# Attention scores from two float32r parts of queries and keys, two heads stacked in the two row halves of TensorE's array

## The diff under test

- q and k are cut in two float32r parts (a rounded one and the rest of it), not three bfloat16 parts. The products high x high, high x low and low x high give 3 x 16 = 48 rows; with the mask row 49, with two rows for the maximum 51. Bytes stored and loaded per head stay nearly the same.
- A buffer of 128 rows holds one head in rows 0 to 50 and another in rows 64 to 114. The matmuls take their operands from one of the two halves, and heads alternate between the halves in the order of the scores and in the order of the pieces for the maximum.
- Pieces of the maximum have an even width (402 keys in place of 401; the last one begins earlier and overlaps).
- The projection drops the second cut: ScalarE makes the first part, VectorE the second, and GpSimd does nothing. The maxima are cut by ScalarE (first part) and VectorE (second part) in place of four GpSimd operations.
- Work on the exponentials, the weighing of values, the number of pieces (5120) and of score matmuls (4544) stays.

```diff
-PARTS = 3
-Q_PART = (0, 1, 2, 0, 1, 0)
-K_PART = (0, 0, 0, 1, 1, 2)
+PARTS = 2
+Q_PART = (0, 0, 1)
+K_PART = (0, 1, 0)
+HALVES = 2
+HALF_ROWS = P // HALVES
+HP = HG // HALVES
...
+def half_rows(stacked, e, lo, hi, n):
+    return stacked[HALF_ROWS * e + lo:HALF_ROWS * e + hi, :, 0:n].bitcast(F32)
...
 def load_block(sp, stacked, source, part, c, g, n, signal):
-    sp.dma_start(stacked[DH * c:DH * (c + 1), :, 0:n],
-                 source[part[c], g * HG * DH:(g + 1) * HG * DH, 0:n].rearrange("(h d) t -> d h t", d=DH)
-                 ).then_inc(signal.sem, 16)
+    heads = source[part[c], g * HG * DH:(g + 1) * HG * DH, 0:n].rearrange("(i e d) t -> e d i t", d=DH, e=HALVES)
+    for e in range(HALVES):
+        sp.dma_start(half_rows(stacked, e, DH * c, DH * (c + 1), n), heads[e]).then_inc(signal.sem, 16)
...
-        parts = sb("parts", [P, R, PARTS, CH], BF16)
+        parts = sb("parts", [P, R, PARTS, CH], F32R)
...
-                nc.vector.tensor_tensor(rest[:, f % R, 0:n], final[:, f % R, 0:n], parts[:, f % R, 0, 0:n],
-                                        ALU.subtract).then_inc(s_r.sem, 1)
+                nc.vector.tensor_tensor(parts[:, f % R, 1, 0:n], final[:, f % R, 0:n],
+                                        parts[:, f % R, 0, 0:n].bitcast(F32), ALU.subtract).then_inc(s_sp.sem, 1)
...
-            def second_part(f):
...
-        @block.gpsimd
-        def _(pool):
-            for f in split:
...
-                nc.gpsimd.tensor_tensor(parts[:, f % R, 2, 0:n], rest[:, f % R, 0:n], parts[:, f % R, 1, 0:n],
-                                        ALU.subtract).then_inc(s_sp.sem, 1)
...
-def piece_width(nk):
-    return -(-nk // -(-nk // CH))
+def piece_keys(nk):
+    n = -(-nk // CH)
+    width = -(-nk // n)
+    width += width % 2
+    return [(min(i * width, nk - width), width) for i in range(n)]
...
-        for key in range(0, nk, width):
-            out.append(((it, key, min(width, nk - key)), bank))
-            bank = (bank + 1) % 3
+        for part, (key, width) in enumerate(piece_keys(nk)):
+            for e in range(HALVES):
+                out.append(((it, part, e), bank))
+                bank = (bank + 1) % 3
...
-        kst = [first_operands[0], sb("kst", [P, HG, T], BF16)]
-        qst = [first_operands[1], sb("qst", [P, HG, T], BF16)]
+        kst = [first_operands[0], sb("kst", [P, HP, T], F32R)]
+        qst = [first_operands[1], sb("qst", [P, HP, T], F32R)]
...
+                        low = HALF_ROWS * e
                         last = pe.matmul(mxp[:, b, 0:n],
-                                         qst[par][0:MAX_ROW, h, c * CH + qt * P:c * CH + (qt + 1) * P],
-                                         kst[par][0:MAX_ROW, h, key:key + n], start=True, stop=True)
+                                         qst[par][low:low + MAX_ROW, h, c * CH + qt * P:c * CH + (qt + 1) * P],
+                                         kst[par][low:low + MAX_ROW, h, key:key + n], start=True, stop=True)
...
-                        last = pe.matmul(scores[0:r, j, :], kst[par][0:KROWS, j, s * P:s * P + r],
-                                         qst[par][0:KROWS, j, c * CH:(c + 1) * CH], start=True, stop=True)
+                        low = HALF_ROWS * (j % HALVES)
+                        last = pe.matmul(scores[0:r, j, :],
+                                         kst[par][low:low + KROWS, j // HALVES, s * P:s * P + r],
+                                         qst[par][low:low + KROWS, j // HALVES, c * CH:(c + 1) * CH],
+                                         start=True, stop=True)
...
+            def first_part(turn_at, n):
+                act.wait_ge(s_mt.sem, s_mt.at(turn_at))
+                act.wait_ge(s_mo.sem, s_mo.at(16 * n))
+                nc.scalar.copy(mparts[:, 0, :], neg[:, :]).then_inc(s_m1.sem, 1)
...
+                        if s == TURN_STEP and u < UB - 2:
+                            first_part(taken_before(U) + TURN_AT + 1, U + 1)
...
+                def leave_rest():
+                    dve.wait_ge(s_m1.sem, s_m1.at(next_unit + 1))
+                    nc.vector.tensor_tensor(mparts[:, 1, :], neg[:, :], mparts[:, 0, :].bitcast(F32), ALU.subtract
+                                            ).then_inc(s_ms.sem, 1)
...
-            def cut_max(turn_at, n):
...
-        m.q_parts = dram("q_parts", (PARTS, D, T), BF16)
-        m.k_parts = dram("k_parts", (PARTS, D, T), BF16)
+        m.q_parts = dram("q_parts", (PARTS, D, T), F32)
+        m.k_parts = dram("k_parts", (PARTS, D, T), F32)
```

More of the change, by code:

```diff
@@ L37 @@
 KROWS = MAX_ROW + PARTS
-KQ = 16 * 2 * len(Q_PART)
-NCONST = 16 * 3
+KQ = 16 * 2 * HALVES * len(Q_PART)
+NCONST = 16 * 3 * HALVES
 CREDIT = 8
@@ L104, in setup_phase @@
         as_f = sb("as_f", [P, NS2])
-        mask_bias = sb("mask_bias", [1, NS2], BF16)
-        const = sb("const", [1, 2, T], BF16)
+        mask_bias = sb("mask_bias", [1, NS2], F32R)
+        const = sb("const", [1, 2, T], F32R)
         left = sb("left", [P, 1])
@@ L154, in _ @@
             nc.gpsimd.memset(ones[:, :], 1.0).then_inc(s_ones.sem, 1)
-            nc.gpsimd.memset(const[:, 0, :], 0.0).then_inc(s_const.sem, 1)
-            nc.gpsimd.memset(const[:, 1, :], 1.0).then_inc(s_const.sem, 1)
+            nc.gpsimd.memset(const[:, 0, :].bitcast(F32), 0.0).then_inc(s_const.sem, 1)
+            nc.gpsimd.memset(const[:, 1, :].bitcast(F32), 1.0).then_inc(s_const.sem, 1)
         @block.scalar
@@ L426, in load_constant_rows @@
     mask = m.mask_row if masked else m.const_rows
[L427 to L431, removed]
+    for e in range(HALVES):
+        for dst, src in ((half_rows(kst, e, MASK_ROW, MAX_ROW, nk), mask[0:1, 0:nk]),
+                         (half_rows(qst, e, MASK_ROW, MAX_ROW, T), m.const_rows[1:2, :]),
+                         (half_rows(kst, e, MAX_ROW, KROWS, nk), m.const_rows[1:KROWS - MASK_ROW, 0:nk])):
+            rows, n = src.shape
+            sp.dma_start(dst, src.unsqueeze(1).broadcast_to([rows, HP, n])).then_inc(signal.sem, 16)
 def projection_phase(nc, m, nload, feature_jobs, token_jobs, rope, operands=None):
-    s_w, s_pr, s_tk, s_rot, s_rv, s_f2, s_p1, s_r, s_p2, s_sp, s_d = (
+    s_w, s_pr, s_tk, s_rot, s_rv, s_f2, s_p1, s_sp, s_d = (
         m.sig[n] for n in ("weights", "proj_ready", "proj_taken", "rot_ready", "rot_taken",
-                           "feat_final", "part1", "rest", "part2", "parts_ready", "dve"))
+                           "feat_final", "part1", "parts_ready", "dve"))
     s_slot = [m.sig[f"stored{i}"] for i in range(4)]
@@ L527, in take_feature @@
                     engine.wait_ge(s_p1.sem, s_p1.at(f - R + 1))
-                    engine.wait_ge(s_r.sem, s_r.at(f - R + 1))
+                    engine.wait_ge(s_sp.sem, s_sp.at(f - R + 1))
             if rope:
@@ L596, in first_part @@
                 nc.scalar.copy(parts[:, f % R, 0, 0:n], final[:, f % R, 0:n]).then_inc(s_p1.sem, 1)
-            def second_part(f):
[L599 to L604, removed]
+            lag = 2 if rope else 0
+            for i in range(NF + lag):
                 if rope and i < NF:
                     take_feature(act, i)
[L607 to L610, removed]
-        @block.gpsimd
-        def _(pool):
-            for f in split:
-                n = feature_jobs[f][2]
-                pool.wait_ge(s_p2.sem, s_p2.at(f + 1))
-                nc.gpsimd.tensor_tensor(parts[:, f % R, 2, 0:n], rest[:, f % R, 0:n], parts[:, f % R, 1, 0:n],
-                                        ALU.subtract).then_inc(s_sp.sem, 1)
+                if stored and 0 <= i - lag < NF:
+                    first_part(i - lag)
     s_w.advance(16 * nload)
@@ L626, in projection_phase @@
     if stored:
-        for s in (s_p1, s_r, s_p2, s_sp):
+        for s in (s_p1, s_sp):
             s.advance(NF)
@@ L630, in projection_phase @@
             s_slot[r].advance(16 * len(range(r, NF, R)))
-def piece_width(nk):
-    return -(-nk // -(-nk // CH))
+def piece_keys(nk):
[3 more added lines that the diff above has]
+    return [(min(i * width, nk - width), width) for i in range(n)]
 def max_pieces(nk, items, bank, turn_after):
     out = []
-    width = piece_width(nk)
     for it in items:
-        for key in range(0, nk, width):
-            out.append(((it, key, min(width, nk - key)), bank))
-            bank = (bank + 1) % 3
-            if len(out) == turn_after:
-                out.append(("turn", bank))
+        for part, (key, width) in enumerate(piece_keys(nk)):
+            for e in range(HALVES):
+                out.append(((it, part, e), bank))
                 bank = (bank + 1) % 3
+                if len(out) == turn_after:
+                    out.append(("turn", bank))
+                    bank = (bank + 1) % 3
     return out, bank
@@ L671, in attention_phase @@
     items = HG * (CH // P)
-    NP = -(-nk // CH)
-    LEAD = 4
-    this = [(0, q) for q in range(LEAD, items)]
+    QT = CH // P
+    keys = piece_keys(nk)
+    NP = len(keys)
+    NPAIR = items // HALVES
```

(81 more changed lines are left out.)

46 lines of the change are left out of this document (14 added, 32 removed).

## What the kernel has to compute

```python
# for each of 16 heads, head size 16
scores = jnp.einsum('bqhd,bkhd->bhqk', q, k) * scale      # 2048 queries x 2048 or 1601 keys
w      = jax.nn.softmax(scores, axis=-1)
out    = jnp.einsum('bhqk,bkhd->bqhd', w, v)
x      = x + out.reshape(B, L, 256) @ proj
```

## Where the time went without the edit

| what | us | share of the span |
|---|---|---|
| device time, median of 3 runs | 5024.15 | |
| span of the profiled execution | 5027.5 | |
| TensorE matmul busy | 4569.4 | 91% |
| TensorE weight load busy | 1830.3 | 36% |
| VectorE busy | 3460.4 | 69% |
| ScalarE busy | 2678.6 | 53% |
| GpSimd busy | 429.3 | 9% |
| VectorE, reduces of the maximum (L901), 5120 of them | 2824.8 | 56% |
| ScalarE, exponentials (L876), 2272 of them | 2208.1 | 44% |
| mean granted TensorE clock | 0.945 of full | |

### Profiler output for the unedited kernel

How to read it: one execution, slowest core, us unless ns; L and a number is a source line. 1 busy time by engine, 2 the same in 40 slices (tenths; PEclk the granted TensorE clock), 3 DMA queues, 4 the chain that set the end, 5 groups by cost and what they waited for, 6 DMA issues and landing times. The chain is left out here.

```text
span 5027.5 us, 77556 instructions
## 1 busy us (share of the span) xinstructions
PE 4569.4 (91%) x23704; PEld 1830.3 (36%) x23704; DVE 3460.4 (69%) x6617; ACT 2678.6 (53%) x3086; POOL 429.3 (9%) x665
## 2 busy tenths in 40 slices
PE   5899899879989888998988989979989987998988
PEld 3322222333323373332334446622222233332337
DVE  6888788478878557887842202478868846887854
ACT  3466566536656544665642211236656653665663
POOL 1100000010000012000010000020000013000012
PEclk9899999989999998999999999989999997999999
DMA  5301200041120004101000010040220004011001
GB/s 165 46 6 22 27 2 2 30 88 13 13 25 2 21 14 89 24 3 24 2 11 0 0 49 0 23 89 2 27 27 2 2 5 95 8 24 25 2 5 35
DMA packets 82876, 131.76 MB, mean 26 GB/s; under 512 B 15409, under 2 KB 60210, under 8 KB 81919
## 3 DMA queue, kind: packets, MB, share of 16 engines
q1 hardware_dynamic: 78448, 122.27, 13.2%
q10 hardware_dynamic: 3982, 3.80, 0.2%
HBM read 93.54 MB, written 32.50 MB: 25 GB/s over the span
## 5 line engine op out<-in xcount | busy, mean ns | idle before, releaser
L901 DVE TENSOR_REDUCE at_mpart<-at_mxp 128x1 f32<-128x401 f32 (+2 forms) x5120 | 2824.8, 613 | 615.0 <-PE at_mxp L776 605.4
L876 ACT ACTIVATE at_probs<-at_scores 128x1024 f32<-128x1024 f32 (+1 forms) x2272 | 2208.1, 1021 | 1040.6 <-PE at_scores L819 1036.7
L803 PE MATMUL at_acc<-at_probs,at_vst 128*32 128x512 f32 (+1 forms) x9088 | 1216.8, 608 | 2.5 <-ACT at_probs L876 2.5
L776 PE MATMUL at_mxp<-k_first,q_first 97*128 97x401 bf16 (+2 forms) x2560 | 925.9, 373 | 124.2 <-PEq L449 112.0
L819 PE MATMUL at_scores<-q_first,k_first 100*128 100x512 bf16 (+1 forms) x2272 | 848.8, 388 | 114.9 <-issue 112.9
L776 PE MATMUL at_mxp<-at_kst,at_qst 97*128 97x401 bf16 (+2 forms) x2560 | 904.7, 356 | 0.7 <-issue 0.7
L819 PE MATMUL at_scores<-at_qst,at_kst 100*128 100x512 bf16 (+1 forms) x2272 | 817.9, 390 | 45.6 <-DMA at_qst<-m_scratch 26.6
L776 PEld LDWEIGHTS at_mxp<-k_first,q_first 97*128 97x128 bf16 x2560 | 250.6, 99 | 793.9 <-DVE at_mpart L901 527.5
L776 PEld LDWEIGHTS at_mxp<-at_kst,at_qst 97*128 97x128 bf16 x2560 | 245.7, 97 | 655.5 <-DVE at_mpart L901 502.7
L819 PEld LDWEIGHTS at_scores<-q_first,k_first 100*128 100x128 bf16 (+1 forms) x2272 | 227.4, 100 | 386.4 <-issue 160.8
L819 PEld LDWEIGHTS at_scores<-at_qst,at_kst 100*128 100x128 bf16 (+1 forms) x2272 | 215.9, 100 | 391.9 <-ACT at_probs L876 145.8
(11 more groups left out here) (199 smaller groups left out, 3332.4 us busy)
## 6 DMA issues: line engine op xcount, KB each, us to landing
q_parts<-pj_parts SPq DMA_DIRECT2D x40, 384.0 KB, 4.5
q_first<-q_parts SPq DMA_DIRECT2D x60, 256.0 KB, 8.8
at_qst<-q_parts SPq DMA_DIRECT2D x60, 256.0 KB, 14.8
k_parts<-pj_parts SPq DMA_DIRECT2D x34, 384.0 KB, 4.0
k_first<-k_parts SPq DMA_DIRECT2D x36, 200.1 KB, 6.2
at_kst<-k_parts SPq DMA_DIRECT2D x36, 200.1 KB, 12.1
k_first<-k_parts SPq DMA_DIRECT2D x24, 256.0 KB, 7.7
at_kst<-k_parts SPq DMA_DIRECT2D x24, 256.0 KB, 14.4
```

The costliest lines, as they stand in the source:

```text
L776: last = pe.matmul(mxp[:, b, 0:n], qst[par][0:MAX_ROW, h, c * CH + qt * P:c * CH + (qt + 1) * P], kst[par][0:MAX_ROW, h, key:key + n], sta ...
L803: last = pe.matmul(acc[32 * j:32 * j + 2 * DH, :], vst[0:r, par, s, j, :], probs[0:r, s % 2, j, :], start=(s == 0), stop=(s == KT - 1))
L876: nc.scalar.activation(probs[0:r, s % 2, 2 * half:2 * half + 2, :], scores[0:r, 2 * half:2 * half + 2, :], ACT.Exp, scale=1.0 / DH ** 0.5) ...
L901: nc.vector.reduce_max(mpart[:, (slot + which) % 2, item, part:part + 1], mxp[:, b, 0:n], AX).then_inc(s_mt.sem, 1)
```

## On the chip

Run time went up by 5.4%.

The changed kernel takes 5289.93 us (median of 4 runs, 5285.37 to 5316.39), the kernel before 5024.78 us (4 runs). The ratio is 1.054, 95% interval 1.051 to 1.056: 265 us slower, where 250 us less was forecast. The profiled execution of the changed kernel spans 5285.6 us.

The account below looks back on a forecast made before the run. TensorE was taken to set the pace, VectorE close behind. Some 1065 steps with pieces at 0.22 us each make 235 us, steps without pieces and the cut some 15 us: 5024 - 250 = 4775 us, range 4680 to 4940 us.

Parts of the forecast that it names:

- What bounds the kernel, and that the halves overlap: Attention steps: TensorE sets the pace at 2.82 us a step, VectorE works 2.47 us; the gain comes from halves working at once.
- its earliest end: Attention step: VectorE's reduces stay as many and as long, so the step ends at their 2.47 us at the earliest.
- The price of the type: Score and maximum matmuls: without overlap each of eight costs 0.015 us more in float32r, so a step grows by 0.12 us.
- A step of 2.60 us: Attention steps with pieces: 2.60 us expected after some starvation of VectorE; 0.22 us gained in each of some 1065 steps, 235 us.
- The eight score and maximum matmuls: Between two weighings: with the halves working at once they need 0.9 to 1.1 us, not 1.7 to 1.8 us.
- this starvation: During a weighing TensorE, in order with three banks in hand, gives VectorE nothing; hence 2.60 us a step expected.
- Projections, cut of the maxima and steps without pieces: Steps without pieces, and the cut that leaves GpSimd in projections and maxima, were to add some 15 us of gain.
- The way to the other side: Halves do not overlap: a step grows by 0.12 us, the time is about 5155 us; chance of slower 0.15.

## Afterwards

### Why the prediction was wrong

**What bounds the kernel, and that the halves overlap: right.** The prediction took TensorE as the limit, VectorE close behind, and the whole gain from two matmuls running at once in the two halves of the array. They do: a piece and a score matmul start within 0.01 us of each other. With the halves kept and the operands put back to bfloat16, in two parts, VectorE was busy 49.2 us in 50 with 2048 keys and the step was 2.49 us, beside the 2.47 us that the prediction gave as its earliest end. That kernel took 4723 us, 300 us less than before, of which 104 us lie in the ordinary units; much of the rest comes with the bytes of q and k, which are halved there.

**The step that failed first: the clock was taken as given.** The prediction read 2.82 us a step from windows at a granted clock of 1.00 and worked out the new step as if it stayed there. It had no sentence on the clock. The main cause of the measured 265 us is that it did not stay. In the attentions with 1601 keys the granted clock over the units was 0.96 to 0.97 before and 0.81 to 0.84 after, by turns at 2.4 and 1.2 GHz. A unit of 4 heads by 512 queries takes 38.9 us at full clock throughout and 45.5 to 47.3 us where its mean clock is 0.74 to 0.78, which adds 181 us over 36 units. In the five stages where pieces for the maximum run without scores the clock was 0.74 to 0.81 before and 0.50 to 0.53 after, which adds 93 us; float32r in the whole array, at the old clock, took only 3 us more there than the kernel before. TensorE was not idle there: in one such stretch it was busy 49.4 us of 50.

What pulled it down is that fewer rows of the array work at a time, and float32r makes it worse. Four runs with nothing overlapping show the part of the rows. With float32r operands in 113 and 115 rows the clock over the units was 0.97 to 0.98 and the kernel took 5245 us; with 66 and 68 rows, a part of them zeros, 0.64 to 0.73 and 6576 us; with 49 and 51 rows 0.50 and 8043 us; with bfloat16 in 49 and 51 rows 0.50 to 0.82 and 6836 us. The number, width and order of the matmuls were the same in all four; each was run once. The changed kernel has the same 49 and 51 rows, twice over while a pair overlaps, and lies between. In the stages without scores, issuing each of its pieces twice did not lift the clock from 0.50; it cost 41 us. The part of the type shows with the halves kept: in bfloat16 the clock over the units with 1601 keys was 0.92 to 0.93, which costs 1.1 us a unit in place of 5.0 us, and the stages without scores took 238 us in place of 317 us.

The page "TensorE: Matmul & The Clock Gate" of the Trainium skill, Part 1, says that a monitor sets the clock by how busy the engine has been. If busy is read as the share of time that the trace shows, the clock would have held with all operands in one half, where TensorE was busy 50.00 us in 50 at 0.50; the measurement decides. Part 3 of the same page of the Trainium skill advises putting matmuls with few rows into different row groups so that they run at once, and the starts within 0.01 us of each other in the changed kernel agree.

**The price of the type: 0.12 us a step was foreseen only for the case without overlap, and too small.** The prediction took from a stream without waits that a float32r matmul costs 0.23 us against 0.22 us. In a step of this kernel two matmuls start after a wait: the first one after the weighing, and the one that waits for VectorE to free a bank. Such a matmul of 512 columns takes 0.50 us in float32r (0.40 us where it follows another) and 0.39 us in bfloat16; its weight load starts with it and takes about 0.2 against 0.1 us. Both matmuls lie on the chain: from the first piece after the weighing to the one that waits for a bank it is 1.28 us in float32r and 1.18 us in bfloat16, from there to the next weighing 0.42 and 0.31 us, and the weighing takes 1.00 us in both. So the step with 2048 keys is 2.70 us in float32r and 2.49 us in bfloat16 with the same halves. Units at full clock, in us, put the two halves of the change side by side:

| operands | 2048 keys | 1601 keys |
|---|---|---|
| bfloat16, whole array (before) | 46.0 | 37.3 |
| bfloat16, halves | 41.1 | 36.5 |
| float32r, whole array | 49.4 | 40.5 |
| float32r, halves (the change) | 44.5 | 38.9 |

The halves bring 4.9 us a unit with 2048 keys and 0.8 to 1.6 us with 1601, the type costs 3.4 us and 2.4 to 3.2 us. So even at full clock the change gains 1.5 us a unit with 2048 keys and loses 1.6 us with 1601. Without the 93 and 181 us that the low clock added, the time would be about 5015 us (an estimate), next to the kernel before. So of the 515 us between the forecast and the measured time the clock accounts for 274 us, and steps that are too long at full clock for the other 240 us.

**A step of 2.60 us: mis-sized, most of all for 1601 keys.** At full clock it measured 2.70 us with 2048 keys (2.78 us as a unit's mean, 2.87 us before) and 2.99 us as a unit's mean with 1601 keys (2.87 us before). The eight score and maximum matmuls were to need 0.9 to 1.1 us between weighings; they take 1.70 us with 2048 keys, because the fourth piece waits for a bank. With 1601 keys the step is 2.81 us even with bfloat16 in the halves: VectorE runs dry during the weighing, here in the changed kernel.

```profile
1355.57 2.51 DVE L928 TENSOR_REDUCE at_mpart<-at_mxp 128x1 f32<-128x402 f32 x5 [0.46 <-PE at_mxp L779]
```

Three banks of about 401 keys last it 1.5 us (its reduces follow each other by 0.48 us), while 1.8 us pass from the last piece's start before a weighing to the first piece's end after it. With 512 keys the banks last 1.8 us against 1.9 us. So VectorE stands idle 0.46 us a step with 1601 keys and 0.22 us with 2048. The prediction named this starvation and priced it alike for both widths.

**Projections, cut of the maxima and steps without pieces: right in kind.** About 15 us were forecast for them together. The stretches before the attentions' first pieces shrank by 10 us and the last units, whose steps carry no pieces, by 18 us.

**The way to the other side was the wrong one.** It was the halves not overlapping, with 5155 us. The halves do overlap, and the kernel became slower all the same. With all operands in one half, where nothing overlaps, it took 8043 us: the clock would have made that case worse too.

**What stays open.** Why the same halves hold the clock better with bfloat16 (0.92 to 0.97 over the units, 0.68 to 0.80 in the stages without scores) than with float32r (0.81 to 0.97, 0.50 to 0.53) was not separated. Nor was why the changed kernel's units with 2048 keys, with the same rows and type, kept the full clock nearly throughout. In the float32r run with 66 and 68 rows the stages without scores held 0.74 to 0.81; whether the rows of zeros in that run count as working, and whether it matters that they reach beyond a half, was not tried. Where units ran at either level, the total of a single run tells only roughly what the arrangement costs.

### What to carry to other kernels

Before you cut the rows that a matmul uses, ask what holds TensorE's clock: a kernel that is bound by TensorE at full clock can lose more by the clock than the freed rows bring, and a busy share of 100% is no sign that it is safe. Read the granted clock in every stage of the trace, the short ones too. Try type and placement one by one: here, in a unit with 2048 keys at full clock, the placement was worth 4.9 us and the type cost 3.4 us, and only both together lost 5.0 us a unit with 1601 keys to the clock. And price a matmul that starts after a wait by its duration, not by the distance in a stream: the two types differ by 0.01 us in the stream and by 0.11 us after a wait.

### What the runs showed of the hardware that was not expected

- TensorE's granted clock fell to 1.2 GHz and stayed there for whole attentions with the engine busy 50.00 us in 50, when the score and maximum matmuls used 49 and 51 rows of one half.
- The same work can run at either level for long: with bfloat16 in one half, units of one attention took 46.1 us at clock 1.00 and 86 us at 0.50; with float32r in 66 and 68 rows 49.4 us and 89.5 us.
- In the changed kernel's attentions with 1601 keys the level alternates, most often after 20 to 31 us, within units that all do the same work.
- A weight load of 128 columns took 0.2 us in float32r and 0.1 us in bfloat16, and a float32r matmul after a wait 0.50 us against 0.39 us.
